# Weighted sum of a top-32 attention with the memory as the stationary operand, router logits by rows

**Trace summary.** The page is one execution under the profiler, slowest core; times in us unless marked ns, Lnnn a source line. Parts: engine busy times, 40 slices in busy tenths (PEclk is TensorE's granted clock), DMA queues, the critical chain, the costliest instruction groups (busy, mean ns, idle before and its releaser), DMA issues.

```text
span 1659.0 us, 27562 instructions
## 1 busy us (share of the span) xinstructions
PE 1530.6 (92%) x6885; PEld 1089.6 (66%) x6886; DVE 1311.5 (79%) x2247; ACT 846.5 (51%) x1561; POOL 715.7 (43%) x931
## 2 busy tenths in 40 slices
PE   6799999999999999999999999997299999989997
PEld 4466667667676666766666666665177777756664
DVE  1999999999999999989999999994344444447887
ACT  3455556565565655656556565554155555532211
POOL 3324355555455455554555545544500000036775
PEclk9899999999999999999999999998599999999999
DMA  5001102012020120201202011021654444424444
GB/s 162 0 1 53 53 13 66 26 53 79 14 65 25 52 78 13 65 26 52 78 13 65 25 52 65 14 64 34 206 158 147 146 142 140 135 86 136 140 136 146
DMA packets 111551, 125.50 MB, mean 76 GB/s; under 512 B 10295, under 2 KB 103278, under 8 KB 111470
## 3 DMA queue, kind: packets, MB, share of 16 engines
q1 hardware_dynamic: 77230, 71.08, 14.0%
q0 software_dynamic: 12352, 33.59, 6.4%
q10 hardware_dynamic: 21888, 19.93, 3.4%
HBM read 78.42 MB, written 46.14 MB: 75 GB/s over the span
## 4 chain that ended last, share of the span: by engine, by line
PE 82%; DVE 7%; issue 5%; ACT 3%; POOL 1%; DMA 0%; SPq 0%; DVEq 0%; ACTq 0%; POOLq 0%
PE scoreP L1184 33%; PE pvP L1335 19%; PE outP L1184 7%; PE turnP L1275 6%; PE turnP L1184 5%; PE pvP L1184 4%; PE turnP L1227 2%; DVE work L1007 2%; PE turnP L1407 2%; PE turnP L1234 2%; DVE best L1003 1%; ACT attT L740 1%; DVE work L997 1%; PE scoreP L1420 1%; DVE best L989 1%
## 5 line engine op out<-in xcount | busy, mean ns | idle before, releaser
L1335 PE MATMUL pvP<-mem,probT 128*128 128x257 f32 (+1 forms) x1664 | 405.5, 384 | 0.0
L567 POOL TENSOR_TENSOR work<-work 128x1024 f32<-128x1024 f32 (+1 forms) x128 | 220.6, 1745 | 403.8 <-ACT work L782 403.8
L1184 PE MATMUL scoreP<-memT,qT 128*128 128x512 f32 (+1 forms) x1024 | 358.5, 502 | 2.9 <-ACT work L732 1.7
L1003 DVE MAX8 best<-work 128x8 f32<-128x1601 f32 x192 | 349.8, 1822 | 9.6 <-DVE work L997 1.1
L1007 DVE MATCH_REPLACE8 work<-best,work 128x1601 f32<-128x1601 f32 x192 | 347.8, 1811 | 1.8 <-issue 1.8
L1335 PEld LDWEIGHTS pvP<-mem,probT 128*128 128x128 f32 (+1 forms) x1664 | 305.4, 192 | 52.4 <-issue 12.8
L1184 PEld LDWEIGHTS scoreP<-memT,qT 128*128 128x128 f32 x1024 | 189.9, 189 | 150.1 <-issue 123.3
L641 POOL DMA_INDIRECT work<-expert_out,gidx x128 | 126.4, 987 | 330.4 <-issue 311.0
L769 ACT ACTIVATE probT<-turnP 128x512 f32<-128x512 f32 (+1 forms) x256 | 132.4, 517 | 262.2 <-PE turnP L1275 262.2
L1275 PE MATMUL turnP<-ident,work 128*128 128x128 f32 (+1 forms) x832 | 137.7, 280 | 41.8 <-ACT attT L740 27.2
L989 DVE MAX8 best<-work 128x8 f32<-128x1601 f32 x64 | 116.3, 1817 | 53.5 <-ACT work L732 53.5
(11 more groups left out here) (172 smaller groups left out, 2226.8 us busy)
## 6 DMA issues: line engine op xcount, KB each, us to landing
mem<-in_ctx_dram SPq DMA_DIRECT2D x16, 1536.0 KB
mem<-expert_in SPq DMA_DIRECT2D x144, 128.0 KB, 2.0
expert_out<-work ACTq DMA_DIRECT2D x144, 128.0 KB, 1.7
res<-in_x_dram SPq DMA_DIRECT2D x16, 512.0 KB, 7.0
out_dram<-res SPq DMA_DIRECT2D x15, 512.0 KB, 3.2
expert_in<-xn,slot_i POOLq DMA_INDIRECT x128, 2.4
memT<-in_L_ffn_Wd_dram SPq DMA_DIRECT2D x2, 1024.0 KB
work<-expert_out,gidx POOLq DMA_INDIRECT x128, 2.8
```

Of the source, the lines that this page charges most:

```text
L567: nc.gpsimd.tensor_tensor(prob[:, a:z], prob[:, a:z], rest[:, j % 2, a:z], ALU.subtract).then_inc(s_masked, 1)
L1003: nc.vector.max(b8, rest[:, q, :]).then_inc(s_topk, 1)
L1184: mm = pe.matmul(to, lhsT, rhs, start=(n == 0), stop=(n == len(terms) - 1))
L1335: mm = pe.matmul(pvP[:, 0:D + 1], probT[0:rows(c), c, :], mem[0:rows(c), mq, c, :], start=(c == 0), stop=(c == SC - 1))
```

**Timings so far.**

- median of 3 runs: 1662.08 us (1660.39 to 1662.13)
- the profiled execution: 1660.77 us, span 1659.0 us
- busy in the span: TensorE, its weight loads: 1530.6 us, 1089.6 us
- VectorE, ScalarE, GpSimd: 1311.5, 846.5, 715.7 us
- matmuls of the weighted sum (128x257, 1664 passes): 405.5 us busy
- matmuls of the scores (1024 passes): 358.5 us busy
- share of the chain that ended last: TensorE 82%, VectorE 7%, ScalarE 3%

**Task.**

```
x = x + read(layernorm(x), ctx, 32)       # x: 16 x 512 x 256, ctx: 16 x 1601 x 256, float32
x = x + ffn(layernorm(x))                 # 16 experts, 2 for each token, and a shared one

read: q = query @ Wq.T + bq;  k = mem @ Wk.T + bk;  v = mem @ Wv.T + bv
      scores = q @ k.T / 16; all but the 32 greatest of each row become -inf
      return (softmax(scores) @ v) @ Wo.T + bo
ffn:  shared = silu(xf @ Sg) * (xf @ Su) @ Sd
      probs = softmax(xf @ Wr);  top 2 -> weights of the experts' outputs
      return routed + shared
```

**Patch.** The weighted sum is made turned: the memory's chunk (128 rows by 128 features) is the stationary operand and the turned probabilities (128 columns) are the moving one, once for each half of the features. Its result is already the turned row that the multiplication with Cvo needs, so the transposes of it go. The sum of the softmax is now made by ScalarE, as the accumulated exponential of the 32 best scores, and the column of ones goes. The first half of the features is summed between the turns of the probabilities; the second half follows it, and at j = 3 it is cut in pieces of two chunks that stand between the turns of the next batch's memory, which are all moved behind the first half. The router's logits are made with the tokens as rows (16 columns for each of four tiles) and not turned any more.

```diff
-        mem = sb("mem", [P, 2, SC, D + 1])
+        mem = sb("mem", [P, 2, SC, D])
...
+    MEM_BEHIND = (0, 1), (2, 3, 4, 5, 6, 7)
# ScalarE
-                if live(t, 3, NT):
-                    src = take()
...
-                    nc.scalar.activation(attT[:], src[:, 0:D].rearrange("p (c n) -> p c n", c=DC), ACT.Copy).then_inc(s_turnread, 1)
...
                 def exp_rest():
                     if live(t, 1, NT):
                         q = (j - 1) % 2
+                        act.wait_ge(s_topk, t * TK - 1)
+                        nc.scalar.activation(best_exp[:], best[:, q, :], ACT.Exp, bias=negmax[:, q:q + 1],
+                                             accum_out=best_sum[:, q:q + 1]).then_inc(s_bsum, 1)
...
-                    if j == 3 and i == 1:
-                        exp_rest()
+                exp_rest()
                 if j != 3:
-                    exp_rest()
                     exp_score()
...
+                if j == 3:
+                    for i in range(DC):
+                        if live(b, -1, B):
+                            copy_qT(i)
+                            for m in MEM_BEHIND[i]:
+                                copy_memT((par + 1) % 2, m)
+                        if i == 0:
+                            exp_score()
                 if live(t, 2, NT):
                     act.wait_ge(s_pv, t - 1)
...
-                    nc.scalar.activation(att[:, j % 2, :], pvP[:, 0:D + 1], ACT.Copy).then_inc(s_att, 1)
+                    nc.scalar.activation(attT[:], pvP[:, 0:D].rearrange("p (c n) -> p c n", c=DC), ACT.Copy).then_inc(s_att, 1)
# VectorE
+            def reciprocal_sum(t, j):
+                q = j % 2
+                dve.wait_ge(s_bsum, t - 1)
+                if since(t, 4):
+                    dve.wait_ge(s_res, t - 3)
+                nc.vector.reciprocal(rsum[:, q:q + 1], best_sum[:, q:q + 1]).then_inc(s_rsum, 1)
...
                     dve.wait_ge(s_score, t * 2 + 2)
+                    if since(t, 2):
+
+                        dve.wait_ge(s_bsum, t - 1)
# TensorE
-                if live(t, 3, NT):
-                    pe.wait_ge(s_att, t - 2)
-                    to = give()
-                    attT_copied = turn.now()
-                    for c in range(DC):
-                        mm = pe.transpose(to[:, c * P:(c + 1) * P], att[:, (j - 3) % 2, c * P:(c + 1) * P], ident[:])
-                    mm.then_inc(s_turn, 1)
...
+                def weigh(h, chunks, mq):
+                    for c in chunks:
+                        mm = pe.matmul(pvP[:, h * P:(h + 1) * P], mem[0:rows(c), mq, c, h * P:(h + 1) * P],
+                                       probT[0:rows(c), c, :], start=(c == 0), stop=(c == SC - 1))
+                    return mm
...
-                            product(give(marks["xn2T"])[0:E, :], [(Wr_sb[:, k, :], xn2T[:, k, :]) for k in range(DC)]).then_inc(s_turn, 1)
...
+                            to = give(marks["xn2T"])
                             for n in range(TPB):
-                                mm = pe.transpose(to[:, n * E:(n + 1) * E], logitT[:, n * P:(n + 1) * P], ident[0:E, 0:E])
+                                mm = product(to[:, n * E:(n + 1) * E],
+                                             [(xn2T[:, k, n * P:(n + 1) * P], Wr_sb[:, k, :]) for k in range(DC)])
...
-                        for c in g:
-                            mm = pe.matmul(pvP[:, 0:D + 1], probT[0:rows(c), c, :], mem[0:rows(c), mq, c, :],
-                                           start=(c == 0), stop=(c == SC - 1))
-                        if i == NG - 1:
-                            mm.then_inc(s_pv, 1)
+                        weigh(0, g, mq)
...
+                done = 0
+                if j == 3 and live(b, -1, B):
+                    for i in range(DC):
+                        query(i)
+                        for m in MEM_BEHIND[i]:
+                            turn_mem(b + 1, (par + 1) % 2, m)
+                            if done < SC - 2:
+                                weigh(1, range(done, done + 2), mq)
+                                done += 2
+                if live(t, 2, NT):
+                    weigh(1, range(done, SC), mq).then_inc(s_pv, 1)
...
-                if j == 3 and live(b, -1, B):
-                    for m in MEM_LATE:
-                        turn_mem(b + 1, (par + 1) % 2, m)
```

More of the change, by code:

```diff
@@ L87, in xattn_moe_kernel @@
     PREP_TURNS = DC * NG + 2 * DC
-    BATCH_TURNS = TPB * (NG + 1) + PREP_TURNS + DC + 2 + 1
+    BATCH_TURNS = TPB * NG + PREP_TURNS + DC + 1 + 1
     MEM_TURNS = DC * NG
-    MEM_BESIDE, MEM_LATE = ((0,), (1,), (2, 3), (4, 5)), (6, 7)
+    MEM_BEHIND = (0, 1), (2, 3, 4, 5, 6, 7)
     assert NG == 4 and DC == 2 and TPB == 2 * DC
@@ L127, in xattn_moe_kernel @@
         hid = sb("hid", [P, FC, T])
-        logitT = hid[0:E, 0, :]
-        att = sb("att", [P, 2, D + 1])
         attT = sb("attT", [P, DC, P])
@@ L133, in xattn_moe_kernel @@
         rowc = sb("rowc", [P, 2, TPB])
+        best_exp = sb("best_exp", [P, 8 * ROUNDS])
+        best_sum = sb("best_sum", [P, 2])
         rsum = sb("rsum", [P, 2])
@@ L212, in reuse @@
             return of[:, at[0] - n:at[0]]
-        assert E // 2 * 2 * F <= SC * (D + 1) and E // 2 * D <= DC * S
+        assert E // 2 * 2 * F <= SC * D and E // 2 * D <= DC * S
         Wgu1_sb = reuse(flat_mem, E * 2 * F).rearrange("p (e f) -> p e f", e=E)
@@ L269, in xattn_moe_kernel @@
         s_pv = sem("pv_done")
-        s_att = sem("att_copied")
+        s_bsum = sem("best_exps_summed")
+        s_att = sem("attT_copied")
         s_proj = sem("proj_done")
@@ L296, in xattn_moe_kernel @@
         s_scat = [sem(f"rows_scattered{i}") for i in range(2)]
-        s_held = {k: sem(f"held_{k}") for k in ("pool", "dve", "pe")}
+        s_held = {k: sem(f"held_{k}") for k in ("pool", "dve")}
         s_count = sem("counts_summed")
@@ L396, in load_mem @@
                 src = ctx_1024[bass.ds(b, 1), :, :]
-                sp.dma_start(mem[:, par, 0:SF, 0:D],
+                sp.dma_start(mem[:, par, 0:SF, :],
                              src[:, 0:SF * P, :].rearrange("a (c p) d -> p (a c) d", p=P)).then_inc(s_mem[par], 16)
-                sp.dma_start(mem[0:SR, par, SF, 0:D],
+                sp.dma_start(mem[0:SR, par, SF, :],
                              src[:, SF * P:S, :].rearrange("a p d -> p (a d)")).then_inc(s_mem[par], 16)
@@ L487, in _ @@
             nc.gpsimd.memset(cum[:], 0.0).then_inc(s_cum, 1)
-            nc.gpsimd.memset(mem[:, :, :, D:D + 1], 1.0).then_inc(s_const, 1)
             nc.gpsimd.memset(memT[:, :, :, S:SP], 0.0).then_inc(s_const, 1)
@@ L497, in _ @@
                 nc.gpsimd.dma_start(Wr_sb[:, c, :], Wr[c * P:(c + 1) * P, :]).then_inc(s_scat[c], 16)
-            pool.wait_ge(s_const, 9)
+            pool.wait_ge(s_const, 8)
             nc.gpsimd.affine_select(out=ident[:], in_=ident[:], compare_op=ALU.not_equal, fill=1.0, base=0,
@@ L734, in step @@
                                          bias=rowc[:, par, j:j + 1]).then_inc(s_score, 1)
-                if live(t, 3, NT):
-                    src = take()
-                    if since(t, 4):
-                        act.wait_ge(s_proj, t - 3)
-                    nc.scalar.activation(attT[:], src[:, 0:D].rearrange("p (c n) -> p c n", c=DC), ACT.Copy).then_inc(s_turnread, 1)
                 def beside(i):
-                    if j == 0 and live(b, 2, B):
+                    if j == 0 and i <= DC and live(b, 2, B):
                         src = take()
@@ L748, in beside @@
                         if i == 2:
-                            nc.scalar.activation(logitT, src[0:E, :], ACT.Copy).then_inc(s_turnread, 1)
-                        if i == 3:
                             nc.scalar.activation(logit[:], src[:, 0:TPB * E].rearrange("p (j e) -> p j e", e=E),
@@ L798, in step @@
                 beside(NG - 1)
+                if j == 3:
[6 more added lines that the diff above has]
+                            exp_score()
                 if live(t, 2, NT):
                     act.wait_ge(s_pv, t - 1)
-                    if since(t, 4):
-                        act.wait_ge(s_proj, t - 3)
-                        act.wait_ge(s_rsum, t - 3)
-                    nc.scalar.activation(att[:, j % 2, :], pvP[:, 0:D + 1], ACT.Copy).then_inc(s_att, 1)
+                    if since(t, 3):
+                        act.wait_ge(s_proj, t - 2)
+                    nc.scalar.activation(attT[:], pvP[:, 0:D].rearrange("p (c n) -> p c n", c=DC), ACT.Copy).then_inc(s_att, 1)
                 if j == 2 and live(b, 2, B):
@@ L810, in step @@
                     signal(s_rankc)
-                if j == 3 and live(b, -1, B):
-                    for m in MEM_LATE:
-                        copy_memT((par + 1) % 2, m)
-                if j == 3:
-                    exp_score()
                 if j == 1 and live(b, -1, B):
@@ L901, in meanvar1 @@
```

(8 more changed lines are left out.)

**Forecast.** TensorE was taken to set the pace, with VectorE near its limit. Savings of 73 us less 18 us for added passes left about 55 us net, of which VectorE lets through about 43: 1619 us, range 1595 to 1650.

**After the run.** The edit saved 1.6% of the run time.

The kernel after takes 1635.68 us (median of 4 runs, 1633.34 to 1635.94) against 1662.11 us: a ratio of 0.9837, 95% interval 0.9822 to 0.9852, or 26.4 us less. Its profiled execution has a span of 1634.2 us.

What follows compares the result with a forecast made beforehand.

Steps and rivals of the forecast that it cites:

- The transposes of the attention row and the wait for their copy go: TensorE's attention loop: transposes (0.22 us) and the hole waiting for ScalarE's copy (about 0.43 us) go, 42 us over 64 tiles.
- Four passes of 128 columns for two of 257, at 114 ns: Weighted sum, each chunk: twice the weight loads make 52 passes add 0.3 us a tile, 18 us in all.
- The upper of its two bounds, 127 ns: Time per weight load, from twelve loads ahead of single columns in 1.52 us; the other figure was 98 ns.
- The rival, 190 ns a pass: Weighted sum: loads do not overlap, 52 passes take 9.9 us, not 5.7; kernel near 1,860 us; slower in all 0.12.
- Logits by rows: Router: sixteen short matmuls of 1.6 to 2.0 us replace some 2.9 us a batch, saving 1.0 us a batch, 16 us.
- Memory turns no longer wait late in the step: Late in the step, TensorE's memory turns stop waiting for ScalarE: an estimated 1 us a batch, 15 us in all.
- TensorE saves about 55 us net; VectorE, near its own limit, lets through 43 of them: Attention loop: TensorE saves about 55 us net; VectorE, with only 5.9% idle, lets through about 43 us.
- In sum 43 us: Whole kernel: the gain of about 43 us let through by VectorE, giving 1619 us; chance of faster 0.83.

**Why the prediction was right in direction and range, and 17 us short.**

The forecast was 1619 us (1595 to 1650), faster; measured are 1635.68 us against 1662.11.

**The main cause of the gain.** TensorE set the pace of the attention loop before, and the change makes its batch of four tiles shorter: from 68.9 us in the kernel before with TensorE's loop written out (137.9 us for two) to 64.8 us where nothing else held it back (a kernel after with the loop written out and a shorter search on VectorE, 1588.8 us in all). VectorE's search, now the slower of the two, lets only part of that through: with TensorE's loop written out the change takes the kernel from 1657.4 to 1616.1 us, 41.3 us less. The measured change is smaller, 26.4 us, because TensorE's loop has become longer in instructions and stands still at each jump back to its start: with the loop written out the kernel after took 1616.1 us, with half the products at twice the length and the loop kept 1618.9 us, and as it is 1635.7 us. So the loop's four jumps cost some 17 to 20 us. (Writing out the loop gained 3.5 us in the kernel before as well, so the 19.6 us may hold as much that is not the gap.)

Point by point:

- *The transposes of the attention row and the wait for their copy go: 0.65 us a tile.* Right, and a little low. The 0.22 us of transposes and the hole are gone, and the eight transposes of the probabilities, which had been torn apart by the hole into 0.45 and 0.66 us, take 0.87 us in one piece. That makes 0.22 + 0.43 + 0.24 = 0.89 us a tile.
- *Four passes of 128 columns for two of 257, at 114 ns: 0.3 us a tile more.* Right in kind, mis-sized: eight passes take 0.89 us, 111 ns each, and 52 of them 5.79 us against 5.65: 0.14 us a tile. The upper of its two bounds, 127 ns, came from dividing the whole length of twelve loads by twelve, and that length holds the way of the last load in full. The rival, 190 ns a pass because the loads do not overlap, did not happen: a load is recorded with 190 ns or more, but they follow one another at 111 ns, so they overlap. The Trainium skill ("TensorE: Matmul & The Clock Gate", section "LDWEIGHTS (loading the stationary operand)") puts a load of 128 columns at 128/1.2, an estimate of 107 ns; by that the twice as many loads would just keep up with 109 ns of columns, and the measured pace of 111 ns agrees. The groups' busy time, 427.0 against 405.5 us, would have said 0.34 us a tile: it counts the modelled ends of the pieces, and there are more pieces now.
- *Logits by rows: 1.0 us less a batch.* Near: the sixteen passes took 1.75 us, inside the 1.6 to 2.0 expected, and the wait for the copy is gone. The step that holds them went from 17.8 to 16.2 us, 1.6 us, of which the point on the transposes explains 0.75: 0.85 is left.
- *Memory turns no longer wait late in the step: 1 us less a batch.* Right in kind, too high. The step that holds them went from 21.4 us (21.7 at a jump) to 20.4 where VectorE does not hold it, 1.0 to 1.3 us, of which the same 0.75 is explained elsewhere: a quarter to half a microsecond is left. It depends on the second half's products standing between the turns: with them whole behind the turns the kernel took 1647.3 us, 11.6 us more.
- *TensorE saves about 55 us net; VectorE, near its own limit, lets through 43 of them.* The mechanism is right, and without the jumps 41.3 us came through, but that the two numbers lie so close is partly luck. TensorE's batch became 4.15 us shorter (68.9 to 64.8 us), 66 us over 16 batches and not 55, and VectorE let through 62% of it and not 78%: two misses that cancel. Part of what VectorE holds back is a cost at its own jumps, which the forecast did not have: it keeps its loop, and where TensorE's loop was written out it stood still for 1.34 to 1.51 us at each of its four jumps, 5.6 us in all. Shortening one of its four search rounds then gave 27.3 us more with TensorE's work unchanged, which shows that it was VectorE that held the loop.
- *In sum 43 us.* This is the step that failed: with TensorE's jumps in it the gain is 26.4 us. The sum took for granted that the loop itself costs what it cost before. The forecast counted the added passes by their time and not by their instructions. In the kernel after TensorE stands still for 3.33 to 3.62 us at each of four jumps, then runs scores of 5.4 us in 7.3 us at a granted clock of 0.6 to 0.7 (8.07 us at the first jump), and VectorE waits over 5 us each time. That the gap comes with the length of the code was shown by halving the number of products at the same work and order: the gap went, and the queue that brings instructions moved 29 packets as before the change, not 71. The Trainium skill ("Runtime: NRT & Kernel Launch", section "Instruction fetch mechanics") says that TensorE holds 128 KiB of instructions, refilled in blocks of 16 KiB, and that a taken branch whose target is not in the current window of two pages forces a fetch of the target page before execution goes on. The trace agrees in kind: 71 packets and 1.16 MB are 16 KB a packet, 42 packets more are fetched once the loop is longer, the stand comes at each jump, and straight code has none (61 packets with the loop written out, and no gap). The sizes are not borne out, and here the measurement decides. The loop runs five turns, so writing it out adds four copies of a turn: in the kernel before that took 48 - 29 = 19 packets, an estimate of 4.75 packets a turn. The written-out kernel after fetches 13 more over its 64 tiles, 1.6 for eight tiles, which makes some 6.4 packets a turn. The turn of 4.75 packets, longer than two pages, jumped back with hardly a stand; the turn of 6.4, shorter than the eight blocks of 128 KiB, stood still. The measured edge for TensorE lies between the two.

What stays open: how the length of the gap follows from what stands before the jump. With 26 passes (3.0 us) behind TensorE's last wait the gap was 1.65 to 2.02 us, with two passes 3.3 to 3.6 us, so what is queued hides some of it, but not one for one. In the kernel before with its sum in two halves (same number of products, 1679.7 us) the gap was 1.6 to 2.0 us. That the time goes to fetching the loop's start again fits the packets and the jumps, but no row shows the fetch that ends a stand; shown is that the stand comes with the jump and with the number of instructions. And where between 4.75 and 6.4 packets a turn the stand begins was not measured.

**What to carry to other kernels.**

Count the instructions that a change adds to a hardware loop, as well as their time: a loop that has grown can pay at every jump (here a turn of some 4.75 packets of instructions paid next to nothing and one of some 6.4 paid 3.5 us and a lower clock behind it), and the signs are idle time by "issue" at the loop's period and more packets in the instruction queue. Longer products, fewer to the turn, or the loop of that one engine written out take the price away (here 17 to 20 of 1636 us). And where a second engine is within some per cent of the one that sets the pace, reckon the gain by its floor, its own jumps included: here 4.2 us a batch of TensorE became 2.6.

**What the runs showed of the hardware that was not expected.**

- A stand of 3.3 to 3.6 us at the jump, with nothing in the profile that TensorE waits for, and a granted clock of 0.61 and 0.69 for the 5 us behind it. With the second half whole behind the memory's turns the clock stayed whole behind all four stands of 1.65 to 2.02 us (scores in 5.64 us). In the kernel before with its sum in two halves the scores took 7.34 us behind stands of 2.03 and 1.91 us and 5.64 us behind those of 1.59 and 1.60. So the length of the stand alone does not decide it: 1.91 us had a lower clock behind it, and 2.02 us did not.
- VectorE stands still at the jumps of its loop too, 1.34 to 1.55 us, in the two kernels where nothing else held it at that place (loop of TensorE written out; half the products).
- Weight loads of 128 columns of float32, each recorded with about 193 ns, follow one another at 111 ns ahead of matmuls of 128 columns. With half the loads, four passes of 256 columns took 0.87 us, 109 ns for 128 columns, so the second load costs some 2 ns.
- Writing out TensorE's loop was worth 3.5 us even in the kernel that had no gap at its jumps.
